# Order of the halves of the relative queries in a fused attention kernel, and the layout of the query rows

## The diff under test

The query operands are laid out by group, head and 1024 positions, so that a placed row is one piece of 2 KB. In layer 2 kind 1 of the relative tiles comes before kind 0, and their placements follow in that order. ScalarE writes a transposed copy of both query halves (`turned`, six more instructions of 1024 elements on each partition), and the tiles of kind 0 read it contiguously; their result is still written at a stride of 4. The copy of the low half lies in the memory of the output projection's weights, whose load in layer 2 moves behind the placements. The inverses of the softmax sums of block 0 move to that memory, those of the other blocks lie in groups whose query rows came before.

```diff
-        qa = sb("qa", [P, BLOCKS, GH, HALF], F16)
-        qb = sb("qb", [P, BLOCKS, GH, HALF], F16)
+        qa = sb("qa", [P, CH, GH, TOK], F16)
+        qb = sb("qb", [P, CH, GH, TOK], F16)
-        wproj_memory = sb("wproj", [P, PAD * PAD])
-        taps_memory = sb("taps_memory", [P, 2, PE_TAPS, P])
+        wproj_memory = sb("wproj", [P, PAD * PAD + 2 * PE_TAPS * P])
+        turned = [piece(stage16, 0), piece(wproj16, 0)]
...
         def inverse_rows(b):
-            return qa32[:, GH * HALF // 2 * b:GH * HALF // 2 * b + HALF]
+            if b == 0:
+                return wproj_memory[:, CH * C:CH * C + HALF]
+            at = GH * TOK // 2 * ((b - 1) // 2) + HALF * ((b - 1) % 2)
+            return qa32[:, at:at + HALF]
...
+        KINDS = {0: (0, 1), 2: (1, 0)}
+        def kind_and_index(l, m):
+            return KINDS[l][m // (SIDE // 4)], m % (SIDE // 4)
...
# place
-                    if t == 0:
-                        to = dst[HD * r:HD * r + HD, NHALF * g:NHALF * g + NHALF, j, :]
-                        own = own.rearrange("p (c n) -> p c n", c=NHALF)
-                    else:
-                        to = dst[HD * r:HD * r + HD, g, j, :]
+                    to = dst[HD * r:HD * r + HD, g, j, :]
# place_rel
-                                what[j:P:GH, :, :].rearrange("p g (c n) -> p (g c) n", c=NHALF))\
+                                what[j:P:GH, :, :])\
# place_rel_high, and place_rel_low in the same way
-                for kind in range(2):
-                    sp.wait_ge(L[l]["rel_hi"], (kind + 1) * SIDE // 4)
+                for n, kind in enumerate(KINDS[l]):
+                    sp.wait_ge(L[l]["rel_hi"], (n + 1) * SIDE // 4)
                     place_rel(sp, l, kind, 0)
...
             sp.wait_ge(L[0]["x_done"], CH * NHALF)
-            load_proj(2, 1)
             for n, (t, g) in enumerate(PLAIN_UNITS[2]):
                 if n == CH:
                     place_rel_high(2)
                 place_high(2, t, g, n)
+            load_proj(2, 1)
...
# relative_tile (TensorE)
-                        q = q16[l][b].rearrange("p g (h w) -> p g h w", w=SIDE)
-                        q = q[:, :, :, pos] if kind == 0 else q[:, :, pos, :]
+                        source = turned[b] if l == 2 and kind == 0 else q16[l][b]
+                        q = source.rearrange("p g (i s) -> p g i s", s=SIDE)
+                        q = q[:, :, :, pos] if l == 0 and kind == 0 else q[:, :, pos, :]
# relative (TensorE)
+                    if kind_and_index(l, m) == (0, 0):
+                        pe.wait_ge(turned_ready, 2 * CH)
...
# plain_qkv (ScalarE)
+                def turn(dst, src):
+                    nc.scalar.activation(dst.rearrange("p (w h) -> p w h", h=SIDE),
+                                         src.rearrange("p (h w) -> p w h", w=SIDE), ACT.Copy)\
+                        .then_inc(turned_ready, 1)
+                def turn_low(g):
+                    act.wait_ge(lay["lo"], g + 1)
+                    turn(turned[1][:, g, :], q16[l][1][:, g, :])
                 for n, (t, g) in enumerate(PLAIN_UNITS[l]):
                     if l == 2 and n == CH:
+                        turn_low(CH - 1)
                         relative(l)
...
+                    if l == 2 and n < CH:
+                        turn(turned[0][:, g, :], kfull[g % 2])
+                        if n >= 1:
+                            turn_low(n - 1)
```

More of the change, by code:

```diff
@@ L150, in build @@
         q3, k3 = ([piece(kb_memory, 2 * i + a) for a in range(2)] for i in range(2))
+        wproj16 = wproj_memory[:, :].bitcast(F16)
+        turned = [piece(stage16, 0), piece(wproj16, 0)]
         q16 = {0: [piece(ka_memory, a, GH * TOK) for a in range(2)], 2: [piece(qfull16, a) for a in range(2)]}
@@ L161, in build @@
         pads = [m.rearrange("p (r c) -> p r c", c=PAD)
-                for m in (wproj_memory[:, :], ka_memory[:, GH * TOK + 2 * CH * TOK:].bitcast(F32))]
+                for m in (wproj_memory[:, 0:PAD * PAD], ka_memory[:, GH * TOK + 2 * CH * TOK:].bitcast(F32))]
         OUT_BANKS = (0, 1, 2, 3, 6, 7)
@@ L173, in build @@
         qfull_slot = slot(qfull[:, :, :].rearrange("p g n -> p (g n)")[:, 0:GH * HALF])
-        qb_slot = slot(qb[:, 0:2, :, :].rearrange("p b h n -> p (b h n)").bitcast(F32))
+        qb_slot = slot(qb[:, 0, :, :].rearrange("p h n -> p (h n)").bitcast(F32))
         ring_slots = {0: arena_slots + [stage_slot], 2: arena_slots + [stage_slot, qfull_slot],
@@ L184, in build @@
         rstd = probs[:, 1, 2:4, :].rearrange("p h n -> p (h n)")
-        pe_taps = [vbias[:, 0:PE_TAPS * P].rearrange("p (i n) -> p i n", n=P),
-                   taps_memory[:, 0, :, :], taps_memory[:, 1, :, :]]
+        pe_taps = [m.rearrange("p (i n) -> p i n", n=P)
+                   for m in (vbias[:, 0:PE_TAPS * P], wproj_memory[:, PAD * PAD:PAD * PAD + PE_TAPS * P],
+                             wproj_memory[:, PAD * PAD + PE_TAPS * P:])]
         pooled = vgroup[:, :, :].rearrange("p t n -> p (t n)")
@@ L267, in build @@
         prepared = sem("prepared")
-        rel_done = sem("rel_done")
+        turned_ready = sem("turned_ready")
         out_written = sem("out_written")
@@ L470, in rows @@
                     sp.wait_ge(lay["rows_read"], b + 1)
-                    sp.dma_start(qa[3 * HD:3 * HD + 1, b, :, :], mrow[0:P:HD, :])\
+                    sp.dma_start(qa[3 * HD:3 * HD + 1, b // NHALF, :, half(b % NHALF)], mrow[0:P:HD, :])\
                         .then_inc(lay["rows_placed"], 16)
@@ L583, in place_rel_low @@
             def place_rel_low(l):
-                for kind in range(2):
-                    pool.wait_ge(L[l]["prep_read"], REL_AT[l] + (kind + 1) * SIDE // 4)
+                for n, kind in enumerate(KINDS[l]):
+                    pool.wait_ge(L[l]["prep_read"], REL_AT[l] + (n + 1) * SIDE // 4)
                     place_rel(pool, l, kind, 1)
@@ L769, in max_tile @@
                     group_ready(0, b // NHALF)
-                mm(banks[:, bank_of_maximum(l, b, n), :], qa[0:3 * HD, b, j, chunk(tq)],
+                at = b % NHALF * HALF + tq * P
+                mm(banks[:, bank_of_maximum(l, b, n), :], qa[0:3 * HD, b // NHALF, j, at:at + P],
                    ka[0:3 * HD, b // NHALF, j, half(h)], True, True).then_inc(lay["max_full"], 1)
@@ L826, in relative_tile @@
             def relative_tile(l, m, bank):
-                kind, i = m // (SIDE // 4), m % (SIDE // 4)
+                kind, i = kind_and_index(l, m)
                 for p in range(4):
@@ L867, in scores @@
                     last = mm(banks[:, j, :], ka[0:3 * HD + 1, b // NHALF, j, chunk(t)],
-                              qa[0:3 * HD + 1, b, j, :], True, False)
-                    last = mm(banks[:, j, :], kb[:, b // NHALF, j, chunk(t)], qb[:, b, j, :], False, True)
+                              qa[0:3 * HD + 1, b // NHALF, j, half(b % NHALF)], True, False)
+                    last = mm(banks[:, j, :], kb[:, b // NHALF, j, chunk(t)],
+                              qb[:, b // NHALF, j, half(b % NHALF)], False, True)
                     if j % 2:
@@ L1657, in plain_qkv @@
                         dve.wait_ge(lay["lo"], before[-1] + 1)
+                    if l == 2 and before and before[-1] < CH:
+                        dve.wait_ge(turned_ready, 2 * before[-1] if before[-1] else 1)
                     for c in range(NHALF):
```

## The program it belongs to

```python
q, k, v = (qkv[0], qkv[1], qkv[2])                  # 12 heads of 32 channels, 1024 tokens
attn = jnp.einsum('bqd,bkd->bqk', q * scale, k)
r_q = q.reshape(b * nh, h, w, hd)
rel_h = jnp.einsum('bhwc,hkc->bhwk', r_q, rh)       # one table row per image row
rel_w = jnp.einsum('bhwc,wkc->bhwk', r_q, rw)       # one table row per image column
attn = attn.reshape(b * nh, h, w, h, w) + rel_h[:, :, :, :, None] + rel_w[:, :, :, None, :]
attn = jax.nn.softmax(attn.reshape(b * nh, hw, hw), axis=-1)
out = jnp.einsum('bqk,bkd->bqd', attn, v)
```

## Where the time went without the edit

| what | value |
|---|---|
| median of 3 runs | 1024.31 us (1023.18 to 1025.04) |
| profiled execution, its time | 1025.19 us |
| profiled execution, its span | 1023.4 us |
| PE busy | 913.4 us (89%) |
| VectorE busy | 637.0 us (62%) |
| GpSimd busy | 505.6 us (49%) |
| ScalarE busy | 444.9 us (43%) |
| chain that ended last | PE 68%, DVE 18%, ACT 5%, POOL 4%, DMA 2%, sync queue 2% |
| layer 2 from its query projections to the first maxima | about 480 to 548 us |
| 528 to 542 us | PE busy 0.44 us of 14.00, DMA 183 GB/s |

### Profiler output for the unedited kernel

One profiled execution on the slowest core, in us unless ns is written; L12 is line 12 of the kernel. 1 busy time (PEld: TensorE's weight loads), 2 busy tenths in 40 slices (PEclk: granted clock), 3 DMA queues, 4 the chain that ended last, 5 costly groups with the idle time before them and its releaser, 6 DMA issues.

```text
span 1023.4 us, 12967 instructions
## 1 busy us (share of the span) xinstructions
PE 913.4 (89%) x5362; PEld 354.5 (35%) x5362; DVE 637.0 (62%) x960; ACT 444.9 (43%) x454; POOL 505.6 (49%) x191
## 2 busy tenths in 40 slices
PE   3999887999999997997857899999996989999988
PEld 2344531333333235433533333333234332222223
DVE  4997888767666353226447867666345587777733
ACT  2365452455555520302220255555552516565561
POOL 0010111588999940000230189888970318888890
PEclk9999996899999996877988899999997989999999
DMA  6021453110000013000393000000002000000001
GB/s 216 1 62 32 68 87 85 42 43 12 12 11 2 12 47 111 1 0 0 93 145 72 8 1 12 7 7 12 12 1 93 1 1 1 12 9 8 9 12 62
DMA packets 28099, 36.32 MB, mean 35 GB/s; under 512 B 7620, under 2 KB 20732, under 8 KB 28040
## 3 DMA queue, kind: packets, MB, share of 16 engines
q1 hardware_dynamic: 25480, 29.20, 11.5%
q0 software_dynamic: 2560, 6.30, 3.6%
HBM read 14.79 MB, written 1.57 MB: 16 GB/s over the span
## 4 chain that ended last, share of the span: by engine, by line
PE 68%; DVE 18%; ACT 5%; POOL 4%; DMA 2%; SPq 2%; issue 1%; DVEq 0%; POOLq 0%; ACTq 0%
PE banks L622 68%; DVE negmax_half L1600 6%; DVE negmax_half L1624 4%; POOL probs L564 4%; DVE probs L1564 2%; DMA ka<-stage 1%; SPq L405 1%; DMA average<-in_average 1%; DVE stats L1760 1%; ACT ka L1350 1%; DVE xn_o L1494 1%; DVE arena L1546 0%; DVE x L1766 0%; ACT probs L1248 0%; DVE values L1489 0%
## 5 line engine op out<-in xcount | busy, mean ns | idle before, releaser
L1624 DVE TENSOR_REDUCE negmax_half<-banks 128x1 f32<-128x512 f32 x384 | 252.2, 688 | 118.1 <-PE banks L622 117.5
L564 POOL TENSOR_TENSOR probs<-probs,arena 128x2048 f32<-128x2048 f32 x52 | 236.1, 4539 | 111.7 <-ACT arena L1400 67.0
L622 PE MATMUL banks<-ka,qa 96*128 96x512 f16 x384 | 154.7, 406 | 23.0 <-DMA ka<-stage 15.0
L1600 DVE TENSOR_REDUCE negmax_half<-banks 128x1 f32<-128x512 f32 x192 | 119.5, 681 | 51.6 <-PE banks L622 51.4
L622 PE MATMUL banks<-qa,ka 97*128 97x512 f16 x384 | 147.9, 385 | 1.2 <-ACT probs L1400 1.2
L622 PE MATMUL banks<-qb,kb 128*128 128x512 f16 x384 | 146.9, 382 | 0.0
L1400 ACT ACTIVATE arena<-banks 128x1024 f32<-128x1024 f32 x100 | 101.7, 1024 | 77.4 <-PE banks L622 74.6
L564 POOL TENSOR_TENSOR probs<-probs,stage 128x2048 f32<-128x2048 f32 x26 | 118.4, 4555 | 11.3 <-ACT stage L1400 8.1
L622 PE MATMUL banks<-xn_o,arena 128*128 128x512 f16 x378 | 92.0, 402 | 15.0 <-DVE xn_o L1494 14.3
L622 PE MATMUL banks<-kb 32*128 32x512 f16 x768 | 85.2, 391 | 15.4 <-DVE negmax_half L1600 11.0
L622 PEld LDWEIGHTS banks<-qa,ka 97*128 97x128 f16 x384 | 37.6, 98 | 104.5 <-ACT arena L1400 31.0
(11 more groups left out here) (207 smaller groups left out, 1189.6 us busy)
## 6 DMA issues: line engine op xcount, KB each, us to landing
probs<-in_wqkv SPq DMA_DIRECT2D x6, 576.0 KB, 6.2
qa<-rinv SPq DMA_DIRECT2D x12, 256.0 KB
qa<-in_wqkv SPq DMA_DIRECT2D x3, 576.0 KB, 8.9
wproj<-in_wproj SPq DMA_DIRECT2D x3, 576.0 KB, 4.0
ka<-in_onehot SPq DMA_DIRECT2D x12, 130.0 KB
x<-in_x SPq DMA_DIRECT2D x3, 512.0 KB, 4.6
kb<-in_onehot SPq DMA_DIRECT2D x12, 128.0 KB
qb<-kb POOLq DMA_DIRECT2D x8, 192.0 KB, 9.0
```

The source lines that it names most:

```text
L564: nc.gpsimd.tensor_tensor(prob(l, b, 0), prob(l, b, 0), prob(l, b, t), ALU.add)\
L622: return nc.tensor.matmul(o, lhs, rhs, start=start, stop=stop, skip_group_check=True)
L1600: nc.vector.tensor_reduce(negmax_half[:, j * QT + tq, h:h + 1], banks[:, GH + j if b == 0 else 6 + n % 2, :], AX.X, ALU.max, negate=True). ...
L1624: nc.vector.tensor_reduce(negmax_half[:, n // 2, n % 2:n % 2 + 1], banks[:, bank_of_maximum(l, b, n), :], AX.X, ALU.max, negate=True).then ...
```

## Expected

The bound was taken to be relative tiles with key projections, then the placing DMAs TensorE waits for. A wait 18.5 us shorter and about 1.5 us of slow matmuls sum to 20 us; with the rival weighed, 1005 us, range 999 to 1012.

## Measured

The edit saved 1.1% of the run time.

| kernel | median us | ratio to before, 95% interval | span of the profiled execution |
|---|---|---|---|
| before | 1024.32 (1023.18 to 1025.04, 4 runs) | | 1023.4 us |
| changed | 1013.41 (1008.62 to 1014.94, 4 runs) | 0.9887 [0.9852, 0.9921] | 1011.2 us |

The change made the kernel faster by 10.9 us; 19.3 us were forecast, in a range of 12 to 25. The page of the changed kernel: span, busy times, and the chain by engine.

What follows compares the result with a forecast made beforehand.

Steps and rivals of the forecast that it cites:

- the chain there: Between 494 and 548 us: relative tiles with key projections behind them, then placing DMAs, for which TensorE stands still 14.98 us.
- the start of the placing: In layer 2, kind 1 of the relative tiles can be placed from 502.5 us instead of 512.7.
- the transposed copy: ScalarE's last three turned copies, about 1.07 us each, run ahead of its evictions, which begin near 498 us.
- The strongest way to slower: ScalarE's transposed reads at four times 1.07 us, evictions 13 us later, DMAs staying at 145 GB/s: 1027 us; slower given 0.02.
- a burst of 21 us at 220 GB/s: Relative terms and keys, 4.6 MB from 502.5 us; TensorE's wait ends near 523, not 541.5: 18.5 us less.
- 1.5 us back from a shorter stop: Slow matmuls behind TensorE's stop, 0.59 us for the first, may be spared in part: about 1.5 us.
- the tile of kind 0: Relative tiles at the eviction's pace, 0.51 us contiguous against 1.97 strided; all out near 507.5 us instead of 517.
- The choice given: Rival: strided write keeps kind 0 tiles at 1.97 us, projections end near 528, gain 14 us, 1010 us; chance 0.35.
- the 20 us in the sum: Whole gain forecast around layer 2's placements: 18.5 us from TensorE's shorter wait and about 1.5 us from slow matmuls.

## Review

### Why the direction held and the size did not

The main cause of the 10.9 us: with kind 1 first and ready at once, the placing of the relative terms in layer 2 begins 8.95 us earlier (24.52 us after the start of the query projections, 33.47 before), and as the DMA engines are nearly full from there until TensorE goes on, TensorE goes on that much earlier. The exchange with its copies and the old layout also began placing early (24.61 us) and took 1016.8 us (ratio 0.9937); the layout alone took 1023.7 us (1.0002).

- Right: that the chain there is relative tiles, then placements, and that TensorE stands still until the latter have landed. Leaving out 0.79 MB of placements, on a queue that TensorE does not wait for at that point, shortened the stretch by 4.3 us.
- Nearly right: the start of the placing. 10.2 us earlier were forecast, 8.95 came. The term that was too small was the transposed copy, taken at the 1.07 us of a plain one; it took 1.9 us, so that ScalarE's evictions began 2.6 us later than forecast. Half of that came back by luck: kind 1 was out 3.1 us after they began, where the forecast had 4.5. The strongest way to slower had it at four times a plain one, which did not come either.
- Wrong, and the step that failed: the DMAs were taken to go at about 145 GB/s because of their 1 KB pieces, as those of the keys, in 2 KB pieces, went at 220, and from it followed a burst of 21 us at 220 GB/s. It took 27.0 us at 163 GB/s, against 28.9 us at 160 before: 1.8 us gained in place of 8. Two groups of transfers had differed in more than one thing, and the difference in rate was put down to the piece. They also differ in their source: the keys are read from 32 neighbouring partitions, the relative terms from every fourth. With neighbouring sources and the same number, size and destination of the pieces (such a kernel computes other numbers), the changed kernel took 1007.3 us and moved 193 GB/s. By the Trainium skill, "SBUF — State Buffer", section on Door 1, the rate of a DMA depends on how many of the 16 ports its partitions reach; by the map there 32 neighbouring partitions reach eight and every fourth partition reaches all sixteen, so the spread sources would be no slower. Here the neighbouring ones were the faster, and the measurement decides.
- Wrong: 1.5 us back from a shorter stop. The matmuls after a stop of 9.6 us were as slow as after 15 us (first one 0.59 us both times, and TensorE's granted clock over the stop 0.62 before and 0.61 after, on its way from the full 2.4 GHz to the 1.2 GHz level), and the next stretch 0.17 us longer. Nor did shorter stops bring it: over the kernels of this case that stretch took 29.0 us behind a stop of 15.0 us, 27.9 behind 12.3, 29.2 behind 9.6, 28.8 behind 7.1, 27.9 behind 5.3 and 28.5 behind 4.0.
- Half right: the tile of kind 0. The choice given was 0.51 us or, if the strided write holds it, 1.97. It took 0.99: the strided read had cost 0.98 us and the strided write costs 0.48. With the write contiguous too, the tiles left at 0.51 us, and the kernel was no faster (1014.3 us), because TensorE waits for the placements, and the DMA engines now moved more bytes before these had landed. The copies still pay, as they keep those engines from running dry: without them, with the tile at 1.97 us, the kernel took 1018.3 us.

Of the 20 us in the sum, 6.5 were lost on the rate, 1.7 on the slow matmuls, 1.2 on the start. The layout's own part beside the exchange stays open: alone it brought nothing, and on top of the exchange 3.4 us by the medians and 5 by the ratios, whose intervals overlap a little. So does the cause of the spread of the changed kernel's runs (1008.6 to 1014.9 us).

### What to carry to other kernels

When two groups of transfers show two rates, list all in which they differ (piece, source partitions, destination, queue, what else runs) before one of them is given the credit, and change that one alone. When the DMA engines are full from the first transfer to the wait's end, count the bytes that will be inside the stretch: starting it earlier moves the end, a faster producer in the middle does not, and may even put other traffic in front of it. A gap in the middle, where the engines have nothing left to move, is the exception, and the row of DMA shares shows it.

### What the runs showed of the hardware

- Transfers from SBUF to SBUF, 192 KB each in pieces of 2 KB (32 partitions, three pieces of each): about 145 GB/s with sources on every fourth partition, 176 to 216 with sources on neighbouring ones. The length of the pieces made little difference: 160 GB/s over the burst with 1 KB and 158 with 2 KB in one pair of kernels, 154 and 163 in the other.
- A tile of twelve matmuls of 96 columns in float16: 1.97 us with operand and result strided (64 bytes in SBUF, 16 in PSUM), 0.99 us with the result alone strided, 0.51 us with neither. The Trainium skill, "SBUF — State Buffer", has it in the section on Door 1 that a non-contiguous PSUM pattern slows down matmuls significantly; the trace agrees, with a factor of about two here.
- ScalarE read 1024 elements at a stride of 32 in 1.94 to 1.99 us (float32) and about 1.9 us (float16), and contiguously in 1.04 to 1.06 us. The tile evictions of kind 0, which write groups of four elements 64 bytes apart, took 0.49 us, no longer than those of kind 1.
- Transfers of two queues that go to different buffers share one throughput: 0.79 MB left out on GpSimd's queue released a wait on the sync queue 4.3 us sooner, at 155 GB/s over the burst against 163.
- Behind its stop ahead of the first maximum, from 4.0 to 15.8 us long in the eight kernels, TensorE ran at the lower of its two clock levels (granted clock 0.50 to 0.52 over the first 2.8 us). Over the stop of 4.0 us the granted clock was 0.75, over one of 5.3 us it stayed at 1.00 and fell only behind it: here the longer of two short stops kept the clock longer.
